# Local attention in six layers: the operands of the product with the values change places, two query blocks become one product, and the four engines' lists get a new order

### Which function is being tuned?

```python
DIM, DEPTH, HEADS, DIM_HEAD, WINDOW, QK_SCALE = 128, 6, 16, 64, 32, 8.0

def local_attention(q, k, v):            # each query sees its own block of 32 and the block before
    bq, bk, bv = (t.reshape(b, h, nw, w, d) for t in (q, k, v))
    bk2, bv2 = look(bk), look(bv)        # [block before, own block]: 64 keys
    mask = (it < jb) | (it > jb + w) | (jb == -1)
    sim = jnp.einsum('bhwie,bhwje->bhwij', bq, bk2) * QK_SCALE
    attn = jax.nn.softmax(jnp.where(mask, -jnp.finfo(sim.dtype).max, sim), -1)
    return jnp.einsum('bhwij,bhwje->bhwie', attn, bv2).reshape(b, h, n, d)

def attn_layer(x, Wqkv, qs, ksc, Wo):
    q, k, v = jnp.split(x @ Wqkv, 3, -1)             # heads of 64
    q, k = l2norm(q) * qs, l2norm(k) * ksc           # then rotary with scales
    ...
    return local_attention(q, k, v).transpose(0, 2, 1, 3).reshape(b, n, INNER) @ Wo

for i in range(DEPTH):
    x = attn_layer(shift_tokens(x), ...) + x
    x = ffn_layer(shift_tokens(x), ...) + x          # layer norm, two matrices, gelu gate
```

### What does the change do?

The product with the values takes the transposed probabilities as weights and streams the values. Its output has the queries on the partitions; it is copied to SBUF by `o_out` (one bank each by ScalarE and VectorE), transposed by TensorE in `output_transposed` (eight transposes a unit) and copied again by `ot_out`. Queries 0 to 63 are one product in the scores and in the values, so that there are three products per head in place of four in the scores (the values had three before too). All score products now stream 64 keys. The band mask is added by products over 64 rows instead of 128, one for each half of the rows. ScalarE now copies all four of the transposed queries and keys and both halves of the values' projection. The rows of the output projection's weights are permuted on the host to match, the banks of the feed-forward pieces change, and the lists of all four engines get a new order (the lists of ScalarE and TensorE are shown below; VectorE's loses the two copies that ScalarE takes over and gains `o_out` of one bank).

```diff
 UNITS = L * B
-MEAN_BANK, VAR_BANK, OUT_BANK = 0, 1, 7
-GATE_BANKS, VALUE_BANKS = (2, 7, 6), (1, 5, 0)
-ORDERS = {"proj": (0, 1, 4, 5, 2, 3), "qkt_ps": (0, 1, 2, 3), "sq": (0, 1, 2, 3), "rotated": (0, 1, 2, 3), "ss": (1, 0, 2, 3), "rot_sum": (0, 1, 2, 3),
-          "keys": (2, 3), "mx": (0, 1), "nb": (0, 1), "p": (0, 1), "rsum": (0, 1), "p_scaled": (0, 1),
-          "pt_ps": (0, 1), "w1_ps": (0, 1, 5, 2, 4, 3), "gelu": (1, 0, 2), "gated": (1, 2, 0), "qkt_act": (0, 1, 2), "qkt_dve": (3,)}
+MEAN_BANK, VAR_BANK, OUT_BANK = 2, 3, 2
+GATE_BANKS, VALUE_BANKS = (3, 4, 2), (1, 5, 0)
+QUERIES = ((0, 2 * WINDOW), (2 * WINDOW, 3 * WINDOW), (3 * WINDOW, 4 * WINDOW))
+ORDERS = {"proj": (0, 1, 2, 3, 4, 5), "qkt_ps": (0, 1, 2, 3), "sq": (0, 1, 2, 3), "rotated": (0, 1, 2, 3), "ss": (0, 1, 3, 2), "rot_sum": (1, 0, 2, 3),
+          "keys": (2, 3), "ot_ps": (1, 0), "mx": (0, 1), "nb": (0, 1), "p": (0, 1), "rsum": (0, 1),
+          "p_scaled": (0, 1), "pt_ps": (0, 1), "w1_ps": (2, 0, 1, 5, 3, 4), "gelu": (2, 0, 1), "gated": (1, 2, 0), "qkt_act": (0, 1, 2, 3)}
...
-    own, row_, key = i[:, None] // WINDOW, i[:, None] % WINDOW, np.arange(WINDOW)[None, :]
+    row_, key, first = i[:, None] % WINDOW, np.arange(WINDOW)[None, :], i[:, None] % (P // 2) < WINDOW
     before, same = np.where(key >= row_, 0.0, -MASKED), np.where(key <= row_, 0.0, -MASKED)
-    band = np.where(own == 0, np.concatenate([same, np.full((P, WINDOW), -MASKED)], 1), np.concatenate([before, same], 1))
+    band = np.where(first, np.concatenate([same, np.full((P, WINDOW), -MASKED)], 1), np.concatenate([before, same], 1))
+    q, k = i[None, :], i[:, None] % (P // 2)
+    query = np.where(q < WINDOW, k == q, k == WINDOW + q % WINDOW)
...
+        query16 = sb("query16", [P, P], BF16)
...
+        d_o, _ = carve(ar2, half2 + 4 * 4 * S + 2 * 4 * S, 2, N)
...
+            def o_out(n, e):
+                if unit(n):
+                    act.wait_ge(sem("o_ps"), n + 1)
+                    copy(d_o[:, e, :], f32v(pair(n) + e)).then_inc(sem(f"o_out{e}"), 1)
+
...
                 for r in range(2):
-                    mm(f32v(pair(n) + r), ident16[:, :], band16[:, :].unsqueeze(1).broadcast_to([P, DH // 2, KW]),
+                    rows_ = slice(DD * r, DD * (r + 1))
+                    mm(f32v(pair(n) + r), query16[rows_, :], band16[rows_, :].unsqueeze(1).broadcast_to([DD, DH // 2, KW]),
                        start=True, stop=False)
                 for t in range(2):
                     for i in range(4):
-                        for w in range(S // WINDOW):
-
-
-
-                            q = slice(w * WINDOW, (w + 1) * WINDOW)
-                            k0 = max(w - 1, 0) * WINDOW
-                            o = (4 * t + i) * KW
+                        for q0, q1 in QUERIES:
+
+                            k0, o = max(q0 - WINDOW, 0), (4 * t + i) * KW
                             for r in range(2):
                                 rows_ = slice(DD * r, DD * (r + 1))
-                                m = mm(bank[pair(n) + r][q, o:o + q.stop - k0], d_qkt[rows_, t, i, q],
-                                       d_qkt[rows_, 2 + t, i, k0:q.stop], start=False, stop=(t == 1 and i == 3))
+                                m = mm(bank[pair(n) + r][q0:q1, o:o + KW], d_qkt[rows_, t, i, q0:q1],
+                                       d_qkt[rows_, 2 + t, i, k0:k0 + KW], start=False, stop=(t == 1 and i == 3))
                 m.then_inc(sem("s_ps"), 1)
 
             def probs_transposed(n, r):
...
                 for r in range(2):
                     for i in range(4):
                         cols = slice((4 * r + i) * DD, (4 * r + i + 1) * DD)
-                        for q0, q1 in ((0, 64), (64, 96), (96, 128)):
+                        for q0, q1 in QUERIES:
                             for e in range(2):
                                 rows_ = slice(e * h, (e + 1) * h)
-                                if q0 == 64:
+                                if q0 == 2 * WINDOW:
                                     value = d_vs[buf][rows_, 1, cols]
                                 elif (q0 == 0) == (e == 0):
                                     value = v[rows_, e, cols]
                                 else:
                                     value = d_vs[buf][rows_, 0, cols]
-                                m = mm(bank[pair(n) + r][rows_, i * S + q0:i * S + q1], value, d_pt[rows_, r, i, q0:q1])
-                    m.then_inc(sem("ot_ps"), 1)
+                                m = mm(bank[pair(n) + e][q0:q1, cols], d_pt[rows_, r, i, q0:q1], value)
+                m.then_inc(sem("o_ps"), 1)
+
+            def output_transposed(n, e):
+
+                if not unit(n):
+                    return
+                pe.wait_ge(sem(f"o_out{e}"), n + 1)
+                for i in range(4):
+                    m = transpose(bank[pair(n) + e][:, i * S:(i + 1) * S], d_o[:, e, i * S:(i + 1) * S])
+                m.then_inc(sem("ot_ps"), 1)
 
...
             for u in range(-3, UNITS + 7):
                 hl, j = u // G, u % G
+                exps(u - 1, 1, 4, 6)
+                exps(u - 1, 1, 6, 8)
+                norms(u + 1)
+                if j == 1:
+                    normed_square(hl - 1)
+                qkt_out(u + 1, 0)
+                if j == 1:
+                    normed_guess(hl - 1)
                 qkt_out(u + 1, 1)
                 pt_out(u - 1, 1)
-                norms(u + 1)
+                squares(u + 2, 0)
                 exps(u, 0, 0, 2)
-                if j == 1:
-                    normed_guess(hl - 1)
-                squares(u + 2, 0)
                 exps(u, 0, 2, 4)
+                o_out(u - 1, 1)
+                qkt_out(u + 1, 2)
+                if j == 1:
+                    table(hl - 1, GELU_TABLES)
+                    gelu(hl - 1, 2)
+                    gelu(hl - 1, 0)
+                squares(u + 2, 1)
+                if j == 1:
+                    gelu(hl - 1, 1)
+                ot_out(u - 1, 1)
+                qkt_out(u + 1, 3)
+                if j == 1:
+                    table(hl - 1, TABLES)
+                exps(u, 0, 4, 6)
+                squares(u + 2, 2)
                 exps(u, 1, 0, 2)
-                ot_out(u - 1, 0)
-                exps(u, 0, 4, 6)
-                squares(u + 2, 1)
                 exps(u, 0, 6, 8)
+                squares(u + 2, 3)
                 exps(u, 1, 2, 4)
-                exps(u, 1, 4, 6)
-                qkt_out(u + 1, 2)
-                exps(u, 1, 6, 8)
-                if j == 1:
-                    table(hl - 1, GELU_TABLES)
+                v_out(u + 2, 0)
                 v_out(u + 2, 1)
-                if j == 1:
-                    gelu(hl - 1, 1)
-                    gelu(hl - 1, 0)
-                squares(u + 2, 2)
-                if j == 0:
-                    normed_square(hl - 1)
-                if j == 1:
-                    gelu(hl - 1, 2)
-                    table(hl - 1, TABLES)
-                squares(u + 2, 3)
-                qkt_out(u + 2, 0)
...
             for u in range(-3, UNITS + 7):
                 hl, j = u // G, u % G
-                if j == 2:
-                    freed_half("gated", hl - 1, 1)
-                scores(u)
-                if j == 2:
-                    ffn_w2(hl - 1)
-                if j == 1:
-                    freed_norm("ln_centred", hl - 1)
                 transposed(u + 1, 0)
+                if j == 1:
+                    variance(hl - 1)
                 transposed(u + 1, 1)
-                if j == 2:
-                    freed_half("y_updated", hl - 1)
                 probs_transposed(u - 1, 1)
                 project(u + 2, 0)
-                if j == 1:
-                    freed(qkt_sem(1), u + 1, 1)
-                    variance(hl - 1)
                 attend(u - 1)
-                if j == 1:
-                    freed_norm("ln_step", hl - 1, 3, 2)
+                transposed(u + 1, 2)
                 project(u + 2, 1)
+                if j == 1:
+                    freed(qkt_sem(2), u + 1, 2)
+                    gates(hl - 1, 2)
+                    gates(hl - 1, 0)
+                output_transposed(u - 1, 1)
+                if j == 1:
+                    freed("o_out0", u - 1)
+                    gates(hl - 1, 1)
+                if j == 1:
+                    freed_half("gelu", hl - 1, 0)
+                transposed(u + 1, 3)
+                if j == 1:
+                    freed("rotated", u + 2, 0)
+                    values(hl - 1, 2)
+                if j == 1:
+                    freed_half("gelu", hl - 1, 1)
+                output_transposed(u - 1, 0)
+                if j == 1:
+                    freed("rotated", u + 2, 1)
+                    values(hl - 1, 0)
+                project(u + 2, 2)
+                project(u + 2, 3)
+                if j == 1:
+                    values(hl - 1, 1)
                 out_projected(u - 1)
-                transposed(u + 1, 2)
```

(175 more changed lines are left out.)

2 lines of the change are left out of this document (1 added, 1 removed).

### Where does the old version spend its time?

The page is one execution under the profiler, slowest core; times in us unless marked ns, Lnnn a source line. Parts: engine busy times, 40 slices in busy tenths (PEclk is TensorE's granted clock), DMA queues, the critical chain, the costliest instruction groups (busy, mean ns, idle before and its releaser), DMA issues.

```text
span 1299.2 us, 39538 instructions
## 1 busy us (share of the span) xinstructions
PE 1216.7 (94%) x16075; PEld 869.7 (67%) x16075; DVE 951.6 (73%) x1826; ACT 792.2 (61%) x2697; POOL 661.0 (51%) x744
## 2 busy tenths in 40 slices
PE   5999799979996899999999999999999999999975
PEld 2887476768992577576767676666767676757662
DVE  5664533356217899898989898998989898989832
ACT  3655112137103588687778788787878777868751
POOL 3777760051002566565646565665656564656520
PEclk8877799989557899999999999999999999999986
DMA  4222121004021111131112111032113120121100
GB/s 138 58 57 53 52 76 41 17 1 132 1 89 58 34 35 35 35 100 34 41 29 83 51 51 34 22 97 51 34 35 100 34 51 19 38 64 35 35 2 16
DMA packets 40120, 63.91 MB, mean 49 GB/s; under 512 B 6774, under 2 KB 21116, under 8 KB 39180
## 3 DMA queue, kind: packets, MB, share of 16 engines
q1 hardware_dynamic: 35820, 53.03, 14.5%
q0 software_dynamic: 4128, 8.46, 2.5%
HBM read 35.75 MB, written 0.56 MB: 28 GB/s over the span
## 4 chain that ended last, share of the span: by engine, by line
PE 82%; DVE 11%; issue 3%; ACT 3%; POOL 1%; DMA 0%; SPq 0%; DVEq 0%; POOLq 0%; ACTq 0%
PE bank L1238 71%; PE bank L1241 11%; DVE ar L1068 1%; ACT ar L553 1%; DVE ar L1071 1%; DVE d_n L1094 1%; DVE ln_t L813 1%; DVE ln_t L811 1%; DVE d_ss L1078 1%; ACT ar L706 1%; DVE mx L1110 1%; DMA row<-rows 0%; DVE xn L821 0%; POOL ar L503 0%; ACT ar L599 0%
## 5 line engine op out<-in xcount | busy, mean ns | idle before, releaser
L1238 PE MATMUL bank<-ar 64*32 64x64 f32 (+7 forms) x12856 | 582.8, 237 | 17.2 <-DVE ar L1168 5.0
L1238 PEld LDWEIGHTS bank<-ar 64*32 64x32 f32 (+4 forms) x12856 | 477.9, 131 | 176.8 <-issue 162.3
L740 ACT ACTIVATE ar<-bank,nb,d_rq 128x64 f32<-128x64 f32 x768 | 308.7, 443 | 5.0 <-DVE nb L1116 4.0
L503 POOL TENSOR_TENSOR ar<-ar 128x512 f32<-128x512 f32 x192 | 244.1, 1274 | 132.5 <-DVE ar L1071 129.2
L553 ACT ACTIVATE ar<-bank 128x512 f32<-128x512 f32 (+1 forms) x344 | 195.1, 604 | 177.2 <-PE bank L1241 166.2
L1238 PE MATMUL bank<-ar,d_xs 128*128 128x512 f32 x576 | 288.9, 616 | 8.8 <-issue 4.2
L1241 PE MATMUL bank<-con,ar 128*128 128x128 f32 x1432 | 203.6, 289 | 20.0 <-POOL ar L512 7.6
L1241 PEld LDWEIGHTS bank<-con,ar 128*128 128x128 f32 x1432 | 173.3, 149 | 63.7 <-issue 32.3
L740 ACT ACTIVATION_READ_ACCUMULATOR ar<-bank,nb,d_rq 128x1 f32 x768 | 187.4, 244 | 0.0
L1238 PEld LDWEIGHTS bank<-ar,d_xs 128*128 128x128 f32 x576 | 99.0, 193 | 91.9 <-issue 66.7
L1078 DVE TENSOR_REDUCE d_ss<-ar 128x8 f32<-128x512 f32 x192 | 130.4, 679 | 23.9 <-ACT ar L706 23.3
(11 more groups left out here) (168 smaller groups left out, 1143.8 us busy)
## 6 DMA issues: line engine op xcount, KB each, us to landing
ar<-ar SPq DMA_DIRECT2D x192, 128.0 KB
ar<-w_qkv SPq DMA_DIRECT2D x6, 1536.0 KB, 7.1
ar<-e_w SPq DMA_DIRECT2D x16, 256.0 KB, 3.1
ar<-maxima_ SPq DMA_DIRECT2D x8, 512.0 KB, 4.2
ar<-w_o SPq DMA_DIRECT2D x6, 512.0 KB, 4.3
ar<-rpe,idx POOLq DMA_INDIRECT x128
ar<-w SPq DMA_DIRECT2D x6, 341.0 KB
ar<-w SPq DMA_DIRECT2D x6, 128.0 KB
```

The lines of the kernel that those rows point to most:

```text
L503: pool.tensor_tensor(d_qk[:, c, :], d_t1[:, c, :], d_t2[:, c, :], ALU.add).then_inc(sem("rot_sum"), 1)
L740: e = act.activation(d_p[:, r, p, :], bank[pair(n) + r][:, p * KW:(p + 1) * KW], ACT.Exp, bias=nb8[:, r, p:p + 1], scale=d_rq[n % 2][:, 2 ...
L1238: return pe.matmul(dst, lhs_t, rhs, start=start, stop=stop, **kw)
```

### How fast was the old version?

| | |
|---|---|
| time, median of 3 runs | 1291.48 us (1291.02 to 1297.47) |
| the profiled execution | 1301.18 us, its span 1299.2 us |
| TensorE products (PE) | busy 1216.7 us, 94% of the span |
| TensorE weight loads (PEld) | 869.7 us, 67% |
| VectorE (DVE) | 951.6 us, 73% |
| ScalarE (ACT) | 792.2 us, 61% |
| GpSimd (POOL) | 661.0 us, 51% |
| chain that ended last, by engine | PE 82%, DVE 11%, ACT 3%, issue 3%, POOL 1% |

### Did it help?

Run time went up by 18.6%.

The changed kernel takes 1536.39 us (median of 4 runs, 1527.03 to 1540.31) against 1294.47 us for the kernel before on the same chip: a ratio of 1.186, 95% interval 1.181 to 1.190, so about 242 us more.

What follows compares the result with a forecast made beforehand. TensorE was taken as the bound in the six attention layers. Per unit -1.5 + 0.05 - 0.15 + 1.05 gave about 0.55 us less, 26 us over 48 units, against 5 us of new waits: 1270 us, range 1240 to 1300.

Steps and rivals of the forecast that it cites:

- TensorE bounds the six layers: In the six attention layers TensorE is the bound, busy 69.57 of 70.00 us in four units.
- Scores and values at 1.5 us each: Per unit, values fall from 2.99 us and scores rise from 1.46 us, each taken as 1.5 us.
- The sum of 1.7 us: Scores or values step of 96 instructions: 32 x 31 + 64 x 11.4 ns, if each width keeps its price.
- its two bounds: Scores or values step: 1.7 us if each width keeps its price, 1.1 us if all go at 11.4 ns.
- Interchanged operands make the values cheaper: Values step of a unit: saves 1.3 us or 1.9 us from 2.99 us, taken as 1.5 us afterwards.
- Band products 0.15 us less, eight transposes 1.04 us more: Per unit on TensorE: band products save 0.15 of their 0.59 us; new output transposes add 1.04 us.
- Copies: ScalarE gains, nobody overtakes TensorE: In four units ScalarE gains 7.4 us to 61.4, VectorE falls to 60.5, beside about 67.5 us of TensorE.
- New waits of 5 us: Longer chain of values, copy, transposes, copy, output projection: 0.1 us of new waits a unit, 5 us.
- The strongest way to a slower kernel: TensorE stands about 1 us a unit at output transposes or early scores for late ScalarE copies: 48 us; slower overall 0.18.
- the gain that was forecast: Over 48 units: about 0.55 us less a unit, 26 us saved, before 5 us of new waits.

### Why was the prediction wrong?

The kernel became 1.186 times as long because in every head one merged product of 64 queries was put ahead of two of 32. The scores and the values of a unit became 96 matrix instructions each, in which weights of 64 columns and of 32 columns alternate, and each change between the two shapes costs TensorE 0.14 us. In a plain unit (one sequence of one layer, with no piece of the feed-forward layer in between) the scores went from 1.4 or 1.5 to 4.07 us and the values from 2.92 to 4.06 us. With the same products sorted by shape, nothing else changed, both steps fell to 2.11 us and the kernel from 1536.39 to 1332.12 us; with the products sorted within each two pairs of heads only, which leaves 7 changes of shape in a step where there were 15, a step was 2.94 us; and the merged scores put alone into the kernel before made that 1417.75 us.

- **TensorE bounds the six layers: right.** In the plain unit after it is busy 19.49 of 19.98 us, and what it gained in work the kernel gained in time.
- **Scores and values at 1.5 us each, from the price per instruction of each shape: wrong, the step that failed.** It took 31 ns for 64 columns and 11.4 ns for 32 from steps in which only one shape of weights ran, and added them as if the mix cost nothing. The sum of 1.7 us was even the upper of its two bounds; the steps measured 4.07 us. Fifteen changes at 0.14 us are 2.1 us of that, and the two shapes in unmixed runs the other 2. So unmixed, too, the sum was short: 2.11 us measured with the products sorted, against 1.5. Sorted, a matrix instruction with 64 columns cost 29 ns, near the 31 that it took, and one with 32 columns 14 ns in place of 11.4, together 1.83 us; the one change that is left and the two ends of the step make the rest. The Trainium skill, TensorEngine Tiling (Array Packing), section Tiling Modes, states that changing the tiling mode, not just the tile, drains TensorE. The traces agree in that the cost goes by the number of changes, 2.11, 2.94 and 4.07 us for 1, 7 and 15 of them; that it is a drain no run here shows.
- **Interchanged operands make the values cheaper: right by itself.** Where all products had 32 columns of weights the values took 1.40 us in place of 2.92, and with the changed kernel's own products sorted by shape 2.11. The change gave it back by its mixture.
- **Band products 0.15 us less, eight transposes 1.04 us more: right.** Measured 0.20 less and 1.06 more.
- **Copies: ScalarE gains, nobody overtakes TensorE: right.** ScalarE is busy 1.86 us more in the plain unit, three copies of 0.6 us.
- **New waits of 5 us: too low, but small.** The scaled probabilities came late from GpSimd by some 0.49 us in a plain unit, 17.6 us in all where it was 3.9 before, and a copy of ScalarE cost 10.9 us where it cost 2.3, together 22 us more.
- **The strongest way to a slower kernel, given as late copies and 1313 us: not the one that happened.** Waits are about a tenth of the loss. With the products sorted by shape the changed kernel still takes 1332 us, by the added transposes, the 0.6 us by which the scores are still longer, and the wait; so the gain that was forecast was not to be had from this form even without the changes of shape.

### What carries over to other kernels?

Price a run of small products by the order in which shapes follow each other as well as by count and shape: where two shapes alternate, sort the products so that each shape comes in one stretch. Keeping one shape with more instructions made the steps shorter still, 1.4 us, but here the kernel took 1392 us that way and 1332 us sorted, as TensorE then stood waiting for its instructions. Read such a step from its start to the next start and against its weight loads, since the busy row calls the lost time work. Before a price per instruction is taken from a trace, look at whether the new step has the same neighbours as the one that it was read from.

### What did the runs show of the hardware?

- A change between weights of 64 rows x 64 columns and 64 x 32, float32 with 64 columns streaming, costs 0.14 us in the scores and in the values alike: steps of the same 96 matrix instructions took 2.11, 2.94 and 4.07 us with 1, 7 and 15 changes.
- With 31 changes in a step, and no alternation between the halves of the rows within a shape, TensorE reads busy without a break for 10.50 us while its mean granted clock is 0.62: it falls to 0.50, 1.2 and not 2.4 GHz, for the last 7.53 us of the step. It is still 0.52 in the 5.80 us of larger products behind it, and 0.99 in a later stretch of 14.90 us of such products.
- With 128 matrix instructions in both steps TensorE stood 41 times, up to 4.8 us, with no releasing engine in the profile, 73.5 us in all; with 128 in one step and 96 in the other, 32.9 us in 23 stops. Each stop ended 1.1 to 1.6 us after a packet of 16 KB had landed in the queue of the kind "instruction" that moves one packet per 128 matrix instructions (114 packets for 14923 instructions, 138 for 17995), so TensorE was waiting for its instructions. The kernel before, with 128 and 96 as well, stood 1.7 us, so that the count of instructions alone does not set the stops.
